# A first tile of expert products between two gating products, with activations ordered by parity

### What does this kernel compute?

```python
h = h + ffn(layernorm(h))          # h: tokens x 64

def ffn(x):
    H = gelu(x @ W1 + b1)          # 64 -> 256 hidden
    probs = softmax(H @ Wg + bg)   # 8 experts
    assign = argmax(probs)
    out = 0
    for e in range(8):             # only the best expert of a token counts
        out += where(assign == e, probs[:, e] * (H @ Wd[e] + bd[e]), 0)
    return out
```

### What does the change do?

For item 0 the activations and their low parts are made parity by parity (h = 0 and h = 1 of parity 0, then those of parity 1), where they were made half by half. TensorE computes the first tile of expert products between the gating products of parity 0 and of parity 1. That tile is written to bank 6, since the gating results of item 0 are in banks 4 and 5; the three banks of `speak` are now used in the order 6, 4, 5. The numbers waited for are worked out by `nth_part`.

```diff
-    pE = bank[4:7]
+    pE = (bank[6], bank[4], bank[5])
...
+    def nth_part(i, h, par):
+
+        return 4 * i + (2 * par + h if i == 0 else pars(i) * h + par) + 1
...
             if i == 1:
-                pe.wait_ge(activated, 2 + 4 * h)
+                pe.wait_ge(activated, nth_part(0, 0, 1) if h == 0 else nth_part(1, 0, 1))
...
-        def judge(i):
-
-            for par in range(pars(i)):
-                pe.wait_ge(parted, 4 * i + pars(i) + par + 1)
+        def judge(i, some=(0, 1)):
+
+            for par in some[0:pars(i)]:
+                pe.wait_ge(parted, nth_part(i, 1, par))
...
             if n >= NE:
                 pe.wait_ge(chosen, n - NE + 1)
-            else:
+            elif n:
                 pe.wait_ge(logits_kept, 1)
...
         keep_warm(10)
-        judge(0)
+        judge(0, (0,))
+        speak(0, 0)
+        judge(0, (1,))
         hide(1, 0)
         turn_logits(0)
         for i, t in TILE_ORDER:
             if i == 0 and t == 2:
                 hide(1, 1)
-            speak(i, t)
+            if (i, t) != (0, 0):
+                speak(i, t)
...
-        activate(0, 0)
-        activate(0, 1)
+        for par in range(2):
+            for h in range(2):
+                activate(0, h, (par,))
...
-        for h in range(2):
-            for par in range(2):
+        for par in range(2):
+            for h in range(2):
                 part(0, h, par)
```

More of the change, by code:

```diff
@@ L1171, in activate @@
             for par in some[0:pars(i)]:
-                n = 4 * i + pars(i) * h + par
-                act.wait_ge(hidden, n + 1)
+                act.wait_ge(hidden, 4 * i + pars(i) * h + par + 1)
                 nc.scalar.activation(hid[i][0][:, h, par, :], pH(i, h)[par][:, 0:cols(i)], ACT.Gelu, bias=g.b1[:, h:h + 1])
                 if i >= 1:
-                    act.wait_ge(parted, 4 * (i - 1) + 2 * h + par + 1)
+                    act.wait_ge(parted, nth_part(i - 1, h, par))
                 nc.scalar.activation(whole[:, h, par, 0:cols(i)], pH(i, h)[par][:, 0:cols(i)], ACT.Gelu,
@@ L1300, in part @@
         def part(i, h, par):
-            n = 4 * i + pars(i) * h + par
             c = slice(0, cols(i))
-            v.wait_ge(activated, n + 1)
+            v.wait_ge(activated, nth_part(i, h, par))
             vec.tensor_tensor(hid[i][1][:, h, par, c], whole[:, h, par, c], hid[i][0][:, h, par, c], ALU.subtract).then_inc(parted, 1)
```

### Where does the old version spend its time?

One profiled execution on the slowest core, in us unless ns is written; L12 is line 12 of the kernel. 1 busy time (PEld: TensorE's weight loads), 2 busy tenths in 40 slices (PEclk: granted clock), 3 DMA queues, 4 the chain that ended last, 5 costly groups with the idle time before them and its releaser, 6 DMA issues.

```text
span 142.6 us, 1921 instructions; the slowest of 8 cores (140.8 to 142.6 us)
## 1 busy us (share of the span) xinstructions
PE 123.4 (87%) x622; PEld 87.4 (61%) x622; DVE 93.0 (65%) x248; ACT 60.8 (43%) x156; POOL 62.4 (44%) x115
## 2 busy tenths in 40 slices
PE   0249999997997998987999989998999999999860
PEld 0105886995984997845844457876376556857430
DVE  3865796495547731511799904457569996987983
ACT  4377937289387258623120134119776021210000
POOL 2838899569839908450000000551003423453471
PEclk9999999999999999999999999999999999999996
DMA  5893000000000000000000000000000001001001
GB/s 89 203 286 132 0 2 2 5 0 0 2 0 0 5 0 0 0 0 0 5 0 0 0 0 0 0 2 0 5 0 0 0 0 37 0 5 36 9 28 37
DMA packets 1531, 3.17 MB, mean 22 GB/s; under 512 B 178, under 2 KB 946, under 8 KB 1522
## 3 DMA queue, kind: packets, MB, share of 16 engines
q1 hardware_dynamic: 1522, 3.06, 7.9%
HBM read 2.53 MB, written 0.52 MB: 21 GB/s over the span
## 4 chain that ended last, share of the span: by engine, by line
PE 70%; ACT 11%; DVE 7%; DMA 3%; POOL 3%; issue 3%; SPq 0%; DVEq 0%; POOLq 0%
PE bank L1089 15%; PE bank L397 10%; PE bank L388 6%; PE bank L407 5%; PE bank L990 5%; DMA a_img<-in_image 3%; PE bank L1097 3%; PE bank L379 3%; PE bank L964 3%; ACT a_sq L539 2%; PE bank L779 2%; PE bank L1037 2%; PE bank L978 2%; ACT h L529 2%; POOL a_guess L659 2%
## 5 line engine op out<-in xcount | busy, mean ns | idle before, releaser
L323 DVE TENSOR_TENSOR a_prod<-bank,a_img 128x504 f32<-128x504 f32 (+1 forms) x36 | 24.0, 683 | 13.0 <-PE bank L388 13.0
L1089 PE MATMUL bank<-WdP,b_hid 128*128 128x512 f32 (+1 forms) x102 | 26.6, 405 | 0.0
L397 PE MATMUL bank<-consts,a_prod 128*128 128x128 f32 x144 | 22.4, 281 | 2.0 <-ACT h L529 2.0
L397 PEld LDWEIGHTS bank<-consts,a_prod 128*128 128x128 f32 x144 | 18.4, 146 | 6.5 <-issue 2.7
L388 PE MATMUL bank<-a_ysb,a_conv 98*128 98x512 f32 x36 | 19.7, 558 | 2.0 <-DVE a_ysb L314 2.0
L1089 PEld LDWEIGHTS bank<-WdP,b_hid 128*128 128x128 f32 (+1 forms) x102 | 17.6, 182 | 5.6 <-issue 1.4
L1445 POOL TENSOR_SCALAR b_var<-b_mv 128x8 f32<-128x8 f32 (+1 forms) x3 | 1.0, 339 | 40.5 <-DVE b_mv L1277 40.5
L1356 DVE TENSOR_TENSOR b_ms<-bank,b_gate 128x512 f32<-128x512 f32 (+1 forms) x17 | 11.6, 681 | 1.9 <-PE bank L1089 1.4
L379 PE MATMUL bank<-a_img,small 128*96 128x512 f32 x8 | 5.9, 836 | 6.1 <-DMA a_img<-in_image 6.1
L950 POOL TENSOR_TENSOR b_quarter<-b_half 128x256 f32<-128x256 f32 (+1 forms) x8 | 5.9, 738 | 10.5 <-DVE b_half L1367 10.3
L388 PEld LDWEIGHTS bank<-a_ysb,a_conv 98*128 98x128 f32 x36 | 7.6, 214 | 4.0 <-issue 3.4
(11 more groups left out here) (216 smaller groups left out, 236.7 us busy)
## 6 DMA issues: line engine op xcount, KB each, us to landing
a_img<-in_image SPq DMA_DIRECT2D x1, 768.0 KB, 8.1
ffn<-in_ffn SPq DMA_DIRECT2D x1, 648.0 KB, 9.5
tokens<-b_res SPq DMA_DIRECT2D x4, 128.0 KB
a_img<-in_image SPq DMA_DIRECT2D x1, 320.0 KB, 4.8
a_ssm<-in_ssm SPq DMA_DIRECT2D x1, 320.0 KB, 9.5
consts<-in_consts SPq DMA_DIRECT2D x1, 196.0 KB, 5.3
bias<-in_bias SPq DMA_DIRECT2D x1, 128.0 KB, 10.5
small<-in_small SPq DMA_DIRECT2D x1, 90.5 KB, 2.6
```

What stands on the lines that cost most here:

```text
L323: vec.tensor_tensor(prod[:, k, :, lo:hi], pW[k % NW][:].rearrange("p (r w) -> p r w", w=HW)[:, :, lo:hi], there[:, :, lo + dw:hi + dw], AL ...
L397: last = nc.tensor.matmul(pS[:, 128 * j:128 * j + 128], prod[:, k, 2 * j:2 * j + 2, :], g.ident, is_transpose=True, start=(k == 0 and j == ...
L1089: last = nc.tensor.matmul(pE[n % NE][0:P], hid[i][value][:, h, t % 2, 128 * (t // 2):128 * (t // 2) + P], WdP[weight][:, h, :], start=(k = ...
```

### How long did it take before?

| | |
|---|---|
| time, median of 3 (144.36 to 144.75) | 144.36 us |
| the profiled execution | 144.71 us, span 142.6 us on the slowest core |
| spans of the 8 cores | 140.8 to 142.6 us |
| mean granted TensorE clock | 0.990 to 1.000 |
| TensorE products busy | 123.4 us (87%) |
| TensorE weight loads busy | 87.4 us (61%) |
| VectorE busy | 93.0 us (65%) |
| ScalarE busy | 60.8 us (43%) |
| GpSimd busy | 62.4 us (44%) |
| chain that ended last, by engine | TensorE 70%, ScalarE 11%, VectorE 7% |

### Did it help?

Run time stayed within half a per cent, up by 0.42%.

The changed kernel took 145.03 us (median of 20 runs, 144.42 to 145.64) against 144.36 us (20 runs, 143.54 to 145.55). The ratio is 1.0042, with a 95% interval of 1.0026 to 1.0059: by the ratio slower by 0.61 us, between 0.38 and 0.85 (the two medians are 0.67 apart). The forecast was 145.15 us.

The account below looks back on a forecast made before the run. The prediction took TensorE's program order, with the tile ahead of the second gating product, to bound the changed stretch. The 0.8 us delay was added to 144.36 us, giving 145.15 us, range 144.4 to 145.7.

Parts of the forecast that it names:

- Parity 0 is complete sooner, but ten idle products hold its gating product back; it starts 0.41 us sooner.: Item 0's first gating product on TensorE: parity 0 complete at 99.35, not 100.5; start at 100.15, not 100.56, after idle loads.
- The second gating product starts 0.8 us later.: TensorE, item 0: gating of parity 0 to about 101.0, tile 1.5 us; second gating product at about 102.5, not 101.72.
- The tile that is gone gives nothing back; the second half of the hidden layer was released by an activation of item 1.: TensorE behind the logits: the half at 107.20 was released by an activation begun at 106.11, so the missing tile saves nothing.
- TensorE will stand idle there for about 1.5 us.: Before the second half of item 1's hidden layer, where the moved tile is missing: about 1.5 us of TensorE idle time.
- The delay reaches the end nearly whole.: From item 1's second hidden half, the last chain runs on TensorE without a break to 129.03; about 0.8 us reaches the end.
- The way to the other side: Tile fits a wider gap before the second gating product, gates on time, 1.5 us partly saved: about 143.7 us; faster: chance 0.10.

### Why the time came out as forecast, and which terms did not

**The cause.** The first tile of expert products was put on the path between the last activation of item 0 and its gates. It held back the second gating product, whose data were ready 1.0 us before it started. With the tile put back behind the logits, and the order by parity kept, the kernel took 144.20 us against 144.16 for the kernel before (ratio 1.0006, 0.9987 to 1.0025), and its last VectorE addition came at 42.67 us, counted from VectorE's first subtraction of item 0, as in the kernel before; in the changed kernel it came at 43.42.

**"Parity 0 is complete sooner, but ten idle products hold its gating product back; it starts 0.41 us sooner."** Idle products are those whose results nobody reads. That they hold the gating product back is right, the size holds for the weight loads alone. Counted from the first weight load of the idle products, the gating loads started at 2.18 us instead of 2.56, 0.38 sooner. But the first gating product itself started at 2.40 instead of 2.56, only 0.16 sooner. That those products are what holds it was shown three ways. With 5 of them in place of 10, the changed kernel's tile fitted in front of the second gating product, the logits came when they did before the change, and the kernel took 143.91 us against 144.16. With 14, everything came 0.90 us later, 145.70 us. The kernel before with 5 didn't move (144.30 us, ratio 1.0005), since its first gating product waits for data that come later. A queue that costs nothing in one order of work takes nearly all of the gain in another: the order by parity was ready 1.15 us sooner and won 0.16 us, by one execution of the changed kernel with the activations put back by halves.

**"The second gating product starts 0.8 us later."** Mis-sized, at +0.99 us. The sum went by weight loads, and by these it was nearly right: 3.72 us after the idle products' first load before, 4.48 after, +0.76. But in the kernel before, the gating loads started out of a wait, with the product right behind the load. In the changed kernel the queue is full, and the loads run 0.22 to 0.23 us ahead of their products (on the slowest core the second gating load started at 101.55 us and its product at 101.78). The products moved by 4.71 - 3.72 = 0.99, and the logits with them. The lengths in the chain that ended last avoid that trap: ten idle products 2.29, four gating products 0.92 and six of the tile 1.39 are 4.60 us, where 4.69 lay between the start of the first idle product (97.09) and that of the second gating product (101.78). The Trainium skill ("TensorE: Matmul & The Clock Gate", section "Step-by-step: what each phase is for") says that TensorE pulls weight loads ahead of running products while these keep their order; the lead of 0.23 us in this trace agrees.

**"The tile that is gone gives nothing back; the second half of the hidden layer was released by an activation of item 1."** This step failed. The timeline of the kernel before showed this half's weight load behind 0.36 us of idle time ascribed to ScalarE. But that activation had ended at 106.79, 0.41 us before the load at 107.20, and the product side had no idle time there: it was still busy with the two tiles, twelve products from 104.24 on. TensorE was what ended last. With a tile fewer ScalarE is last, and the half starts 3.20 us after the turn of the logits instead of 3.56. So 0.36 of the 0.99 us came back, and the half moved by 0.63. ScalarE is late there with the logits: its last activation before the half stands in its list behind the step of item 0's gates, for which it waited 0.37 us on VectorE. That ScalarE now sets that start was shown by four more products in front of it (0.9 us of TensorE): the half started at the same 10.33 us and the kernel took 144.78 us against 143.98, a ratio of 1.0055 (1.0029 to 1.0081) where the changed kernel itself had 1.0042. The kernel with 5 idle products shows the same 0.36 us from the other side: with the logits on time, its half started at 9.34 instead of 9.70.

**"TensorE will stand idle there for about 1.5 us."** On its product side it was 0.94, mainly for the same reason: the forecast took away the tile's whole length from a stretch in which TensorE had been behind ScalarE already. The tile was also shorter there, 1.37 us (3.03 for two tiles, 1.66 for one) where 1.5 was taken.

**"The delay reaches the end nearly whole."** Right, from the second half of the hidden layer on. The delay was 0.63 there, 0.66 at the bias products, and 0.75 at item 1's logits and at the end. The small rise has a visible place, the turn of item 2's normalized tokens: before, its load came 0.33 us after VectorE's result, now right behind it, as VectorE's result was still 1.0 us late (15.97 and 16.97 us from the first subtraction). That was read from the two traces and not tried by itself. In the kernel with 5 idle products the same step let 0.25 of the 0.36 us through.

Two errors of opposite sign, 0.19 us too little for the delay of the gating product and the logits and 0.36 too little for what is given back, with 0.12 us picked up later, left 0.75 in the traces where 0.8 was forecast; the times give 0.61 (0.38 to 0.85). The side and the size came out, but the sum was partly lucky. (144.36 + 0.8 is 145.16 and not 145.15, which changes nothing.)

The way to the other side, a gap wide enough for the tile, did not exist with ten idle products: the tile's six products, which take 1.39 us, started about 0.4 us before the data of the second gating product let its load start. With five idle products they started about 1.4 us before it (100.04 against 101.41 on the slowest core), which was just enough.

### What carries over to other kernels?

Work moved into a gap is free only if it starts early enough to end before the next step's data are there, so look at what stands in the in-order queue ahead of it, idle products included. A weight load can stand ahead of its product (0.23 us here with a full queue, 0.00 to 0.02 out of a wait): take starts from the product rows, or lengths from the chain. And before an engine is called the releaser, compare its end with the start it is said to have released: idle time on the weight-load side means a wait only if the product side is idle as well.

### What did the hardware show beside this?

Idle products of 128 columns of weights and 512 columns of data took 0.23 us each back to back, at a granted clock of 1.00 (2.4 GHz): four more moved the logits by 0.91 us and the end by 0.90, and ten took 2.29 us in the chain. The Trainium skill ("TensorE: Matmul & The Clock Gate", section "Wait — 56ns, not 53.3ns?") has 215.7 ns from start to start for 512 columns at that clock; the 229 ns of the chain here, on operands of type float32r, are 6% more, and the measurement decides.

In the profiled executions, taking five of ten idle products away lowered no granted clock in the stretch behind them. The changed kernel's windows on its slowest core with ten, and with five (us, busy time of TensorE's products, its loads, VectorE, ScalarE and GpSimd, granted clock, DMA share, GB/s), first ten:

```profile
99.00:104.00 5.00, 5.00 (x28) 2.85 (x27) 1.89 (x3) 2.87 (x6) 0.00 (x0) 1.00 0.01 3
104.00:107.30 3.30, 2.36 (x16) 1.68 (x17) 2.63 (x12) 2.54 (x6) 0.00 (x0) 1.00 0.00 0
```

and then five:

```profile
99.00:104.00 5.00, 5.00 (x30) 2.83 (x29) 2.04 (x4) 3.65 (x7) 0.00 (x0) 1.00 0.01 3
104.00:107.30 3.30, 2.36 (x13) 1.47 (x12) 2.88 (x13) 2.19 (x6) 0.00 (x0) 1.00 0.00 0
```
